# The normalised x1 turned by VectorE and DMA instead of TensorE, in a fused state-space mixer and channel mixer

### What is the reference?

```python
def attention_part(x, A, Wb, bb, Wc, bc, Wd, bd, Wdelta, bdelta):
    delta = softplus(einsum('btc,ch->bth', x, Wdelta) + bdelta)
    A_bar_log = delta * -softplus(A)
    B_bar = delta * (einsum('btc,ch->bth', x, Wb) + bb)
    A_log_cum = clip(cumsum(A_bar_log, axis=1), -20.0, 20.0)
    A_log_cum_shifted = concatenate([zeros_like(A_log_cum[:, :1, :]), A_log_cum[:, :-1, :]], axis=1)
    h = exp(A_log_cum) * cumsum(B_bar * exp(-A_log_cum_shifted), axis=1)
    return einsum('bth,hc->btc', h, Wc) + bc + einsum('btc,cd->btd', x, Wd) + bd

def ffn_part(x, W_r, W_k, W_v, mu_r, mu_k):
    x_prev = concatenate([zeros((B, 1, C)), x[:, :-1, :]], axis=1)
    xr = mu_r * x + (1.0 - mu_r) * x_prev
    xk = mu_k * x + (1.0 - mu_k) * x_prev
    r = sigmoid(einsum('btc,dc->btd', xr, W_r))
    k_act = square(relu(einsum('btc,dc->btd', xk, W_k)))
    return r * einsum('btc,dc->btd', k_act, W_v)

# x is (2, 4096, 512) float32, the hidden size is 128
x = x + layernorm(attention_part(layernorm(x), ...))
x = x + layernorm(ffn_part(layernorm(x), ...))
```

### What does the change do?

For tiles 1 to 14, x1n is turned in place by VectorE, two blocks at a time, with transposes of 32x32 blocks (turn_x1n). SyncE then issues 16 DMAs (move_x1T) that put the 32x32 blocks in place in x1T. The TensorE transposes and the ScalarE copies out of PSUM stay for tiles 0 and 15 only. The waits that guarded their PSUM banks go. x1n and x1T are laid out by blocks of tokens. The order of work on all engines is changed, in the prologue and the last tile too; in TensorE's step, proj_b and two of att_x now stand ahead of k_product. The core of the diff (the orders are shown for step alone, the loads at the start not at all):

```diff
-        x1n = sb("x1n", [P, 2, CH, TILE // 2])
-        x1T = sb("x1T", [P, 2, CH, TILE // 2])
+        x1n = sb("x1n", [P, TB, DM])
+        x1T = sb("x1T", [P, TB, CH, P])
...
+        x1n_turned, s_x1T = sem("x1n_blocks_transposed"), sem("x1T_moved")
...
+        def turned_by_dma(t):
+
+            return not isinstance(t, int) or 1 <= t < NT - 1
...
+        def move_x1T(eng, engine, t, gs):
+
+            engine.wait_ge(x1n_turned, 2 * t)
+            turned = x1n[:, :, :].rearrange("p b (c k) -> p (b c) k", c=CH)
+            moved = x1T[:, :, :, :].rearrange("p b c k -> p (b c) k")
+            for g in gs:
+                for q in range(QUADS):
+                    eng.dma_start(moved[q * Q:(q + 1) * Q, :, g * Q:(g + 1) * Q],
+                                  turned[g * Q:(g + 1) * Q, :, q * Q:(q + 1) * Q]).then_inc(s_x1T, 16)
...
+            def move_all_x1T(t):
+                move_x1T(sp, sp, t, range(QUADS))
...
                 load(1, 1, 0)
+                move_all_x1T(1)
 
             def step(t, par, j):
                 store(t, par, j)
                 move_xT(t + 1)
                 if not (isinstance(t, int) and t >= NT - 2):
                     load(t, par, j)
+                move_all_x1T(t)
...
                 pe.wait_ge(xlo_done, 4 * t + 4)
                 if after(t, 1):
                     pe.wait_ge(delta_done, t)
-                if after(t, 2):
-                    pe.wait_ge(evac_done, 4 * t - 1)
                 three(z_bank[:, :], [(wdelta_hi[:, c, :], wdelta_lo[:, c, :], xT_hi[:, c, :], xT_lo[:, c, :])
                                      for c in range(CH)]).then_inc(z_ready, 1)
 
...
                     pe.wait_ge(s_wlo[1], 1)
                 if after(t, 1):
                     pe.wait_ge(bbar_done, t)
-                if after(t, 2):
-                    pe.wait_ge(evac_done, 4 * t)
                 three(b_bank[:, :], [(wb_hi[:, c, :], wb_lo[:, c, :], xT_hi[:, c, :], xT_lo[:, c, :])
                                      for c in range(CH)]).then_inc(b_ready, 1)
 
             def att_x(t, tb):
-                if tb == 0 and after(t, 2):
-                    pe.wait_ge(w_done, 4 * t - 4)
+                if after(t, 2):
+                    pe.wait_ge(w_done, 4 * t - 7 + tb)
...
             def step(t, par, j):
                 u = t - 1
                 proj_z(t)
+                proj_b(t)
+                att_x(t, 0)
+                att_x(t, 1)
                 k_product(u, 0)
                 k_product(u, 1)
                 k_product(u, 2)
-                proj_b(t)
-                att_x(t, 0)
                 k_product(u, 3)
+                att_x(t, 2)
                 att_h(t, 0)
-                att_x(t, 1)
                 att_h(t, 1)
-                att_x(t, 2)
                 att_h(t, 2)
                 att_x(t, 3)
                 att_h(t, 3)
                 r_product(u, 0)
                 r_product(u, 1)
                 r_product(u, 2)
-                t2(t, 0)
-                t2(t, 1)
                 r_product(u, 3)
-                t2(t, 2)
-                t2(t, 3)
                 v_product(u, 0)
                 v_product(u, 1)
                 v_product(u, 2)
...
             def x1n_block(t, par, tb):
                 if tb % 2 == 0:
                     act.wait_ge(nm[2], 2 * t + tb // 2 + 1)
-                normalise(x1n_tokens(tb), x1[:, par, tb, :].rearrange("p (c k) -> p c k", c=CH), 2, tb).then_inc(x1n_done, 1)
+                if tb == 0 and after(t, 2):
+                    act.wait_ge(s_x1T, MOVED * (t - 1))
+                normalise(x1n[:, tb, :], x1[:, par, tb, :], 2, tb).then_inc(x1n_done, 1)
 
             def x1T_block(t, tb):
-                act.wait_ge(t2_ready, 4 * t + tb + 1)
-                nc.scalar.copy(x1T_tokens(tb),
+                act.wait_ge(t2_ready, 4 * (t > 0) + tb + 1)
+                nc.scalar.copy(x1T[:, tb, :, :],
                                t2_bank(t, tb)[:, :].rearrange("p (c k) -> p c k", c=CH)).then_inc(evac_done, 1)
 
             def sigmoid(u, tb):
...
                 elif c == 0:
                     if isinstance(u, int) and u == 0:
                         act.wait_ge(s_const, CONSTANTS)
-                    act.wait_ge(evac_done, 4 * u + 4)
+                    if turned_by_dma(u):
+                        act.wait_ge(s_x1T, MOVED * u)
+                    else:
+                        act.wait_ge(evac_done, 4 if u == 0 else 8)
...
             def step(t, par, j):
                 u = t - 1
                 scale_prev(u, 1, 0)
                 load_exp_log()
-                k_relu(u, 0)
-                softplus_exp_log(t)
                 scale_prev(u, 1, 1)
                 u4_block(t - 2, 2)
-                k_relu(u, 1)
+                u4_block(t - 2, 3)
+                softplus_exp_log(t)
+                scale_prev(u, 1, 2)
+                scale_prev(u, 1, 3)
+                k_relu(u, 0)
                 k_hi(u, 0)
                 k_square(u, 0)
-                u4_block(t - 2, 3)
-                scale_prev(u, 1, 2)
+                xn_block(t + 1, 1 - par, 0)
+                xn_block(t + 1, 1 - par, 1)
+                k_relu(u, 1)
                 k_hi(u, 1)
+                decay(t)
+                xn_block(t + 1, 1 - par, 2)
+                k_relu(u, 2)
                 k_square(u, 1)
-                decay(t)
-                xn_block(t + 1, 1 - par, 0)
-                scale_prev(u, 1, 3)
-                xn_block(t + 1, 1 - par, 1)
-                xn_block(t + 1, 1 - par, 2)
                 xn_block(t + 1, 1 - par, 3)
-                k_relu(u, 2)
                 k_relu(u, 3)
                 mix_round(u, 1, 0)
                 k_hi(u, 2)
                 mix_round(u, 1, 1)
                 mix_round(u, 1, 2)
-                k_square(u, 2)
                 mix_round(u, 1, 3)
                 sigmoid(u, 0)
                 k_hi(u, 3)
+                sigmoid(u, 1)
+                k_square(u, 2)
                 xT_hi_block(t + 1, 0)
                 x1n_block(t, par, 0)
+                k_square(u, 3)
                 x1n_block(t, par, 1)
-                k_square(u, 3)
-                sigmoid(u, 1)
-                xT_hi_block(t + 1, 1)
-                x1T_block(t, 0)
-                sigmoid(u, 2)
-                x1T_block(t, 1)
                 x1n_block(t, par, 2)
                 x1n_block(t, par, 3)
-                x1T_block(t, 2)
-                x1T_block(t, 3)
+                xT_hi_block(t + 1, 1)
+                xT_hi_block(t + 1, 2)
+                sigmoid(u, 2)
+                sigmoid(u, 3)
+                xT_hi_block(t + 1, 3)
+                u4_block(u, 0)
+                u4_block(u, 1)
                 scale_prev(t, 0, 0)
-                sigmoid(u, 3)
                 scale_prev(t, 0, 1)
-                xT_hi_block(t + 1, 2)
                 scale_prev(t, 0, 2)
                 mix_round(t, 0, 0)
                 scale_prev(t, 0, 3)
                 mix_round(t, 0, 1)
-                xT_hi_block(t + 1, 3)
                 mix_round(t, 0, 2)
                 mix_round(t, 0, 3)
-                u4_block(u, 0)
-                u4_block(u, 1)
...
+            def turn_x1n(t, half):
+                dve.wait_ge(x1n_done, 4 * t + 2 * half + 2)
+                blocks = x1n[:, 2 * half:2 * half + 2, :].rearrange("p b d -> p (b d)")
+                v.transpose(blocks, blocks).then_inc(x1n_turned, 1)
...
             def step(t, par, j):
                 u = t - 1
+                softplus_clamp(t)
                 ln1_stats(t + 1, 1 - par, j + par, 0)
-                softplus_clamp(t)
                 ln1_stats(t + 1, 1 - par, j + par, 1)
-                mix_col0(u, 1 - par, 1)
                 ln1_stats(t + 1, 1 - par, j + par, 2)
                 ln1_stats(t + 1, 1 - par, j + par, 3)
                 decay_sum(t, par)
+                mix_col0(u, 1 - par, 1)
                 decay_steps(t)
-                mix(u, 1, 0)
                 k_lo(u, 0)
                 input_term(t)
+                mix(u, 1, 0)
                 mix(u, 1, 1)
                 mix(u, 1, 2)
                 recurrence(t, par)
+                mix(u, 1, 3)
+                state_split(t, par)
                 k_lo(u, 1)
-                state_split(t, par)
                 turn_xn(t + 1)
-                mix(u, 1, 3)
+                att_sum(t, par, j, 0)
                 mix_lo_part(u, 1, 0)
                 mix_lo_part(u, 1, 1)
-                att_sum(t, par, j, 0)
                 att_sum(t, par, j, 1)
+                mix_lo_part(u, 1, 2)
                 att_stats(t, par, 0)
+                mix_lo_part(u, 1, 3)
                 att_stats(t, par, 1)
-                mix_lo_part(u, 1, 2)
                 att_sum(t, par, j, 2)
-                mix_lo_part(u, 1, 3)
+                att_sum(t, par, j, 3)
+                att_stats(t, par, 2)
+                att_stats(t, par, 3)
                 att_add(t, par, 0)
                 att_add(t, par, 1)
```

(211 more changed lines are left out.)

202 lines of the change are left out of this document (93 added, 109 removed).

### What does the profiler show before the change?

How to read it: one execution, slowest core, us unless ns; L and a number is a source line. 1 busy time by engine, 2 the same in 40 slices (tenths; PEclk the granted TensorE clock), 3 DMA queues, 4 the chain that set the end, 5 groups by cost and what they waited for, 6 DMA issues and landing times.

```text
span 911.5 us, 12477 instructions
## 1 busy us (share of the span) xinstructions
PE 886.7 (97%) x3936; PEld 717.1 (79%) x3936; DVE 740.5 (81%) x1383; ACT 568.6 (62%) x928; POOL 288.4 (32%) x486
## 2 busy tenths in 40 slices
PE   4989999999999999999999999999999999999996
PEld 3768888888888888888888888888888888888885
DVE  6998987969879797887969879798897969877574
ACT  5487746766466675746857466675647857465543
POOL 3563321424132242322424133242321424122114
PEclk9999999999999999999999999999999999999998
DMA  8014041230403214041130413214041140401002
GB/s 334 1 47 93 0 93 47 61 79 5 95 38 78 60 46 92 0 92 46 56 82 0 95 43 75 64 46 92 0 92 46 52 86 0 93 1 47 1 0 93
DMA packets 136728, 54.06 MB, mean 59 GB/s; under 512 B 119168, under 2 KB 119168, under 8 KB 136192
## 3 DMA queue, kind: packets, MB, share of 16 engines
q1 hardware_dynamic: 136704, 53.76, 22.6%
HBM read 22.29 MB, written 16.78 MB: 43 GB/s over the span
## 4 chain that ended last, share of the span: by engine, by line
PE 96%; DVE 1%; ACT 1%; DMA 0%; SPq 0%; issue 0%; POOL 0%; DVEq 0%; POOLq 0%; ACTq 0%
PE av L271 15%; PE av L270 15%; PE av L272 15%; PE kr L272 13%; PE kr L270 13%; PE kr L271 13%; PE zb L270 2%; PE zb L271 2%; PE zb L272 2%; PE bb L271 2%; PE bb L270 2%; PE bb L272 2%; PE bb L339 1%; PE zb L339 1%; DMA x1n<-in_w_c_dram 0%; PE kr L327 0%
## 5 line engine op out<-in xcount | busy, mean ns | idle before, releaser
L1311 POOL TENSOR_TENSOR smalls<-smalls 128x2 f32<-128x2 f32 (+2 forms) x118 | 44.5, 377 | 534.4 <-DVE smalls L853 534.3
L943 DVE SCALAR_TENSOR_TENSOR mixf<-x1T,vecs,mixf 128x512 f32<-128x512 f32 x128 | 93.9, 747 | 74.4 <-ACT mixf L576 74.3
L851 DVE BATCH_NORM_STATS2 smalls<-x 128x6 f32<-128x512 f32 x192 | 129.9, 677 | 6.4 <-DMA x<-in_x_dram 4.1
L565 ACT ACT_TABLE_LOAD x15 | 19.2, 1283 | 141.2 <-PE kr L272 141.2
L270 PE MATMUL kr<-mix_hi,wk_hi 128*128 128x512 f32 x256 | 101.6, 397 | 1.8 <-issue 1.8
L270 PE MATMUL av<-wv_hi,ka_hi 128*128 128x512 f32 x256 | 102.3, 400 | 0.0
L1313 POOL TENSOR_TENSOR smalls<-smalls 128x2 f32<-128x2 f32 (+2 forms) x118 | 98.8, 837 | 9.2
L1364 POOL TENSOR_TENSOR x<-x,sig 128x512 f32<-128x512 f32 x60 | 88.0, 1479 | 42.7 <-ACT sig L527 42.7
L271 PE MATMUL kr<-mix_lo,wk_hi 128*128 128x512 f32 x256 | 101.3, 396 | 0.0
L272 PE MATMUL kr<-mix_hi,wk_lo 128*128 128x512 f32 x256 | 101.3, 396 | 0.0
L270 PE MATMUL av<-wd_hi,xT_hi 128*128 128x512 f32 x256 | 101.1, 395 | 0.0
(11 more groups left out here) (130 smaller groups left out, 1969.1 us busy)
## 6 DMA issues: line engine op xcount, KB each, us to landing
x<-in_x_dram SPq DMA_DIRECT2D x15, 1024.0 KB, 5.4
out_dram<-x SPq DMA_DIRECT2D x15, 1024.0 KB, 4.3
xTs<-xn SPq DMA_DIRECT2D x224, 64.0 KB, 2.3
x<-in_x_dram SPq DMA_DIRECT2D x4, 256.0 KB, 3.6
x<-in_w_d_dram SPq DMA_DIRECT2D x1, 1024.0 KB, 6.8
xTs<-in_w_v_dram SPq DMA_DIRECT2D x1, 1024.0 KB, 11.3
x<-in_w_k_dram SPq DMA_DIRECT2D x1, 1024.0 KB, 13.3
sig<-in_w_r_dram SPq DMA_DIRECT2D x1, 1024.0 KB, 15.2
```

What stands on the lines that cost most here:

```text
L851: v.bn_stats(stats[:, kind, tb % 2, :], in_ap).then_inc(bn[kind], 1)
L943: v.scalar_tensor_tensor(mixed, x1T[:, :, c, :], mu, mixed, ALU.mult, ALU.add).then_inc(mixf_done, 1)
L1311: g.tensor_tensor(vare[:, kind, s], mv[:, kind, s, 1], epsilon[:, 0:blocks], ALU.add).then_inc(ve[kind], 1)
```

### How long did it take before?

| | |
|---|---|
| time, median of 3 runs | 915.14 us (913.43 to 915.25) |
| the profiled execution's own time | 913.31 us |
| its span in the profile | 911.5 us |
| TensorE matmuls (PE) busy | 886.7 us, 97% |
| VectorE (DVE) busy | 740.5 us, 81% |
| ScalarE (ACT) busy | 568.6 us, 62% |
| GpSimd (POOL) busy | 288.4 us, 32% |
| share of TensorE in the chain that ended last | 96% |
| proj_z of one tile starts at, of the next at | 485.56, 540.43 us |
| one DMA of those that place the blocks of xT, from issue to landing | 2.3 us |

### Did it help?

About level: a run takes 0.37% less time than it did.

The changed kernel takes 911.77 us (median of 7 runs, 911.0 to 912.7) against 915.25 us in the runs of before beside it; the ratio is 0.9963 (95% interval 0.9953 to 0.9973). It is faster by 0.4%. The forecast was 930 us and slower.

The account below looks back on a forecast made before the run. The prediction took a loop through VectorE's in-order work as the bound: its terms sum to 56.4 us a tile, 1.5 over before, and thirteen turns cost 13 to 20 us, giving 930 us, range 909 to 941.

Parts of the forecast that it names:

- softplus_clamp to the last x1_stats: VectorE's stretch within a tile: 34.0 us before, estimated at 32.0 to 32.5 us without idle time and with the fourth ln1_stats behind the clamp.
- this loop: Closed through VectorE's in-order work, GpSimd, ScalarE, SyncE's DMAs and mixing: 56.4 us a tile, 1.5 more than before.
- the wait at r_product: TensorE, no longer the bound, would wait at r_product for the split of the mixed values; no separate size given.
- a wait at k_product: TensorE would also wait at k_product, though later k_products hide the DMAs from TensorE; no size given.
- The transposes: Sixteen a tile taken off TensorE: 0.88 us per group of eight, two groups, fourteen tiles, 24.6 us at best.
- TensorE's own tile: TensorE's period per tile without the transposes: 53.1 us, against 54.87 us before.
- The forecast's own way to the other side: Quick scales and overlaps counted as serial keep VectorE's loop under 54 us, TensorE the bound: about 900 us; faster 0.20.
- the sum of the loop: VectorE stretch, scales, x1n pair, half a turn, issues with landing, mixing and hand-overs: stated as 56.4 us a tile.
- Hand-overs: Passing work between engines around VectorE's loop, added as a separate term of 0.5 us.
- Issues and landing: Sixteen DMA issues by SyncE, 10.8 us, the last landing 2.3 us after its issue began: together 12.5 us.
- the scales on GpSimd: From GpSimd's scales until ScalarE starts the second pair of x1n: 2.8 us.
- some: The new prologue and tail may give some time back; no size given.

### Why was the prediction wrong?

**Main cause of the measured outcome.** The change made TensorE's own work shorter by 1.4 us a tile (54.87 us before, 53.45 us once nothing held it up), but closed a loop through VectorE's fixed order that takes 54.85 us: softplus_clamp to the last x1_stats 31.38 us, scales, x1n and turn 5.45 us, 16 DMA issues and the last landing 12.20 us, mixing 5.82 us. TensorE's tile had been 54.87 us. The two are equal, so the 13 middle tiles gave 713.61 us against 713.35 before, and TensorE spends most of the saved time waiting, 1.1 us a tile at r_product for the last split of the mixed values. That the loop sets the tile is shown by changes of the issues alone: with 1 of 16 DMAs issued by ScalarE the kernel took 904.99 us, with 8 of 16 it took 891.52 us, with the same bytes cut into 20 DMAs 944.97 us, against 911.77 us.

**Where the small gain came from.** The profiled executions differ by 2.0 us, and 2.3 us were there when tile 2 started: tile 1's transposes (some 1.8 us, an estimate) and shorter waits of TensorE between the starts of tiles 1 and 2 (1.52 instead of 3.65 us), less 1.67 us of a later tile 1. This is read from the two traces; no run took the prologue apart. The other 1.4 us of the 3.5 us between the medians (915.25 and 911.77 us) are in no trace.

**What held, and what held in part.** The forecast named this loop as the new bound and the wait at r_product as its sign, and both came. It had a wait at k_product too, which did not come in the middle of the kernel: k_product now starts behind proj_b and two att_x, and with TensorE's former order put back the kernel took 1010.33 us, with a wait of 6.9 us a tile there. The transposes were put at 1.76 us a tile, 24.6 us in all at best, and TensorE's own tile at 53.1 us: with half of the issues on ScalarE, so that the wait was gone, a tile took 53.45 us, so the transposes were worth 1.42 us. The forecast's own way to the other side, a loop under 54 us with TensorE still the bound, did not come either.

**The step that failed: the sum of the loop.** It was forecast at 56.4 us, 1.5 us over TensorE's former tile (the terms as stated add up to 56.4 to 56.9), and measured 54.85 us. An error of 3% in the loop is all of the difference between 20 us slower and no change. Its parts:

- softplus_clamp to the last x1_stats on VectorE, the largest: 32.0 to 32.5 us forecast, 31.38 us measured. One operation, the scaling of cum in decay_steps, was taken over at its old length, a median of 1.158 us, and took 0.484 us after. With these 0.67 us the stretch would have come to 32.05 us, inside the forecast. Before, it had run beside one of GpSimd's final adds of a tile (y_add), and after it does not. The timeline of GpSimd before, then of VectorE before (tiles 0 and 1 and one from the middle), then of VectorE after:

```profile
549.47 2.27 POOL L1364 TENSOR_TENSOR x<-x,sig 128x512 f32<-128x512 f32 x1 [2.00 <-ACT sig L527]
```

```profile
24.82 0.49 DVE L901 TENSOR_SCALAR cum<-cum,smalls 128x513 f32<-128x513 f32 x1
...
52.43 0.46 DVE L901 TENSOR_SCALAR cum<-cum,smalls 128x513 f32<-128x513 f32 x1
...
550.88 1.15 DVE L901 TENSOR_SCALAR cum<-cum,smalls 128x513 f32<-128x513 f32 x1
```

```profile
555.24 0.48 DVE L905 TENSOR_SCALAR cum<-cum,smalls 128x513 f32<-128x513 f32 x1
```

  Before, GpSimd's add ends at 551.74 us, inside VectorE's operation; after, both y_add stand ahead of the scales, and GpSimd's last operation there ends at 555.10 us. The kernel before shows both cases by itself: in tiles 0 and 1 nothing of GpSimd runs beside the scaling, and it takes 0.49 and 0.46 us; in the other 14 tiles an add does, and it takes 1.15 to 1.17 us. By the Trainium skill, page "SBUF — State Buffer", section "SBUF: two separate sides", the two engines share a pair of ports under an exclusive lock, which VectorE's two-port modes need. The rows agree in that the scaling ends only after the add; it does so 0.29 us later, less than the 0.48 us that it takes alone, so they do not show a full block. No run here took GpSimd's add away by itself.
- Hand-overs were put at 0.5 us. From the end of the pair of x1n to the second turn it is 0.04 us, from the end of the turn to the first issue 0.03 us, and the scales, issues and mixing, timed from start to start, hold theirs.
- Issues and landing: 12.5 us forecast, 12.20 us measured; the scales on GpSimd 2.8 us forecast, 2.62 us measured.

The rest of the miss follows: with no loss in the middle, what was left was the prologue, which the forecast had only allowed "some" for.

**A refinement the runs forced.** From the mixes to the recurrence the loop has legs side by side: VectorE's clamp and statistics, and ScalarE's way to the logarithm, of nearly the same length; and GpSimd's scales with xn ahead of decay, which had 1.0 us to spare in the changed kernel (decay ended at 503.68 us, the recurrence started at 504.71 us). With clamp, 0.66 us of the first leg, taken out of it, the kernel took 910.23 us; with exp and log moved ahead on ScalarE as well it took 912.46 us, as the scales and xn then ended later. From the turn of x1n to the mixes no other leg showed: there one issue less gave 0.47 us a tile.

### What carries over to other kernels?

When work moves from the bound engine to a chain of other engines and DMAs, look for the loop that the fixed orders close through it, and set its length beside the bound engine's period; if they lie within 2 or 3%, the sign of the result is not known until each term is right. Terms measured from start to start hold their hand-overs, and an operation's old duration is only good if the same neighbour runs beside it after. A row of small DMAs from one queue costs its issues: here moving half of them to an idle engine's queue took the kernel from 911.77 to 891.52 us.

### What was new about the hardware?

- SyncE's queue takes 0.67 us for each of these 64 KB DMAs (16 in 10.7 us), while each lands 2.3 us after its issue; with ScalarE's queue issuing at the same time the 8 of SyncE took 6.26 us (0.78 us each), the 8 of ScalarE 7.05 us (0.88 us each), and a DMA landed after 4.0 us. Halves of 32 KB cost little less to issue: 20 issues, 8 of them halves, took 13.27 us.
- The scaling of 128x513 float32 on VectorE took 1.15 us with GpSimd's add beside it and 0.46 to 0.49 us without, within one kernel too.
- With TensorE's former order, a wait of 7 us at k_product was followed by a stretch at a granted clock of 0.54, about the lower of its two levels (1.2 of 2.4 GHz): matmuls started every 0.43 us instead of 0.23. The windows of that kernel (stretch, us, busy us of PE, PEld, DVE, ACT and POOL with instructions, granted clock, DMA share, GB/s):

```profile
538.00:546.50 8.50, 1.56 (x8) 0.97 (x6) 5.65 (x11) 5.94 (x10) 2.02 (x5) 0.79 0.18 27
546.50:550.00 3.50, 3.50 (x9) 2.77 (x10) 3.23 (x8) 3.46 (x6) 1.29 (x2) 0.54 0.00 0
550.00:553.00 3.00, 3.00 (x15) 2.46 (x14) 2.72 (x7) 2.97 (x6) 2.77 (x6) 1.00 0.19 73
```

  Seven matmuls took 3.16 us from the first start (546.47 us) to that of the eighth, 1.5 us more than at 0.23 us each, about the difference between the 3 us expected for b and the 4.29 us measured. The waits of 1.1 us at r_product in the changed kernel left the clock at 1.00 (512 to 520 us).
